# A graph layer on one core: the accumulator filled before the read-back, the attention weights turned after it, eight sets aggregated between its segments

### Which function is being tuned?

```python
xn = layernorm(x)
msgs = edge_weight[:, None] * (xn @ W)[dst]
AHW = segment_sum(msgs, src, num_segments=12500)      # the graph part
x = x + (AHW + b) + linear_attention(xn, Wq, Wkv, Wproj, bproj)
x = x + mixture_of_experts(layernorm(x))              # 8 experts, top 2
```

### What was edited?

The weights, as they come from DRAM, and the two bias rows no longer lie in the tail of the accumulator but in buffers of their own. The bias rows are loaded early and added by GpSimd before its scatter of the lists. ScalarE fills ten pieces of the accumulator behind its last copy of the sorting stage, and the other four once the tile rows are counted, both ahead of the first join. TensorE aggregates sets 0 to 7 behind segments 3 to 10 (before: sets 0 to 4 behind segments 7 to 11, sets 5 to 7 behind the last), and turns the weights after the last segment, through banks 4, 5, 7 and 4 (before: behind segment 4, through banks 0 to 3). VectorE takes its set turns 1 and 2, 3 to 5, and 6 behind its first three parts and turn 7 behind the last (before: 1, then 2 to 4, then 5 to 7 behind the second, the third and the last).

```diff
@@ -102,7 +102,8 @@
     WEIGHT_FIRST = CONTEXT_FIRST + CONTEXT_SETS * PAIRS
     MIX_FIRST = WEIGHT_FIRST + SETS
     MIX_END = MIX_FIRST + MIX_SETS * PAIRS
-    AHEAD_SETS = 5
+    AHEAD_SETS, AHEAD_SEG = RING, 3
+    EARLY_FILL = 10
     XG = 8
     XGROUPS = -(-NB // XG)
     assert MIX_END < TSETS and TSETS * SET <= TC and 2 * PAIRS == NB and PAIRS % 2 and RING == 2 * SETS
...
@@ -229,8 +232,6 @@
         acc_flat = acc[:, :, :].rearrange("p b c -> p (b c)")
         LENT = NB // 7 - 3
         lent = acc_flat[:, 7 * LENT * CR:NB * CR]
-        w_nat = lent[:, 0:8 * C].rearrange("p (a c) -> p a c", c=C)
-        bias_in = lent[:, 8 * C:10 * C].rearrange("p (a c) -> p a c", c=C)
         iota_tile = lent[:, 10 * C:10 * C + TC]
         past_tile = lent[:, 10 * C + TC:10 * C + TC + TC // 2].bitcast(BF16)
         assert 10 * C + TC + TC // 2 <= 21 * CR
...
@@ -512,6 +515,8 @@
             sp.dma_start(block_dram.rearrange("(s p j) -> p s j", p=P, j=P),
                          block_a[:, :, :].rearrange("p (s h) j -> p s (h j)", h=2)).then_inc(s_block_dram, 16)
             sp.wait_ge(s_block_dram, 16)
+            sp.dma_start(bias_in[:, 0, :], gnn_b.partition_broadcast(P)).then_inc(s_bias, 16)
+            sp.dma_start(bias_in[:, 1, :], mix_bproj.partition_broadcast(P)).then_inc(s_bias, 16)
             for j in range(3, XGROUPS):
                 sp.wait_ge(s_x_read, j - 2)
                 load_group(j)
@@ -547,8 +552,6 @@
             for slot in range(4):
                 sp.wait_ge(s_xt_out[slot], STORED[slot])
                 sp.wait_ge(s_h_out[slot], STORED[slot])
-            sp.dma_start(bias_in[:, 0, :], gnn_b.partition_broadcast(P)).then_inc(s_first_w, 16)
-            sp.dma_start(bias_in[:, 1, :], mix_bproj.partition_broadcast(P)).then_inc(s_first_w, 16)
             for seg in range(RSEG):
                 if seg == 2:
                     sp.dma_start(w_nat[:, 0:2, :], mix_Wq.rearrange("(a p) c -> p a c", p=P)).then_inc(s_wload, 16)
@@ -709,6 +712,8 @@
             def pass_gate():
 
                 pool.sem_inc(s_passed, 1)
+            pool.wait_ge(s_bias, 32)
+            pool.tensor_tensor(bias_row[:, :], bias_in[:, 0, :], bias_in[:, 1, :], ALU.add).then_inc(s_bias_row, 1)
             pool.wait_ge(s_zeroed, 16 * G8)
             for c in range(K):
                 pool.wait_ge(s_placed_out, c + 1)
...
@@ -745,11 +751,6 @@
             steps.settle()
             pool.engine_nop().then_inc(s_late, 1)
 
-
-            pool.wait_ge(s_first_w, 48)
-            steps.done(pool.tensor_tensor(bias_row[:, :], bias_in[:, 0, :], bias_in[:, 1, :], ALU.add))
-            steps.settle()
-            pool.engine_nop().then_inc(s_late, 1)
 
             def gather_set(k):
                 pass_gate()
@@ -956,6 +957,22 @@
                     store_xt(g + 1)
                     copy_h(g + 1)
 
+            def fill_acc(piece):
+                act.activation(acc[:, 7 * piece:7 * piece + 7, 0:C], bias_row[:, :].unsqueeze(1).to_broadcast([P, 7, C]),
+                               ACT.Copy).then_inc(s_acc_made, 1)
+            act.wait_ge(s_bias_row, 1)
+            act.wait_ge(s_hot_w, K)
+            act.wait_ge(s_looked, M)
+            act.wait_ge(s_found, M)
+            for piece in range(EARLY_FILL):
+                fill_acc(piece)
+            act.wait_ge(s_zeroed, 16 * G8)
+            act.wait_ge(s_blank, 16 * N_BLANKS)
+            act.wait_ge(s_proj, PAIRS)
+            act.wait_ge(s_tile_psum, -(-TC // 512))
+            for piece in range(EARLY_FILL, NB // 7):
+                fill_acc(piece)
+
 
             found_bf = found[:, :, :].rearrange("p t w -> p (t w)").bitcast(BF16).rearrange("p (t c) -> p t c", c=PIECES)
             def join(seg):
@@ -967,13 +984,10 @@
             def copy_weights():
                 for i in range(4):
                     act.wait_ge(s_wt_psum, i + 1)
-                    ps = bank[i][:, :].rearrange("p (k a n) -> p k a n", k=KC, a=2)
+                    ps = bank[[4, 5, 7, 4][i]][:, :].rearrange("p (k a n) -> p k a n", k=KC, a=2)
                     into = [w_cat[:, :, 2 * C:3 * C], w_cat[:, :, 0:C], w_cat[:, :, C:2 * C], wp_t[:, :, :]][i]
                     act.activation(into.rearrange("p k (a n) -> p k a n", a=2), ps, ACT.Copy).then_inc(s_wt, 1)
 
-            def fill_acc(piece):
-                act.activation(acc[:, 7 * piece:7 * piece + 7, 0:C], bias_row[:, :].unsqueeze(1).to_broadcast([P, 7, C]),
-                               ACT.Copy).then_inc(s_acc_made, 1)
             join(0)
             for seg in range(RSEG):
                 if seg + 1 < RSEG:
@@ -981,13 +995,7 @@
                 act.wait_ge(s_back_psum, seg + 1)
                 act.activation(found_bf[:, seg * P:(seg + 1) * P, :],
                                bank[4 + seg % 2][:, :].rearrange("p (c t) -> p t c", c=PIECES), ACT.Copy).then_inc(s_back_out, 1)
-                if seg == 1:
-                    act.wait_ge(s_late, 3)
-                if seg == 6:
-                    copy_weights()
-                for piece in range(2 * seg - 2, 2 * seg):
-                    if 0 <= piece < NB // 7:
-                        fill_acc(piece)
+            copy_weights()
 
 
             def split_k(unit, first=False):
@@ -1259,20 +1267,19 @@
                 last.then_inc(s_agg, 1)
 
             def turn_weights():
-                pe.wait_ge(s_tile_row, -(-TC // 512))
                 pe.wait_ge(s_wload, 16 * 3)
                 for i in range(4):
+                    if i == 3:
+                        pe.wait_ge(s_wt, 1)
                     for k in range(KC):
                         for a in range(2):
-                            last = nc.tensor.transpose(bank[i][:, (k * 2 + a) * P:(k * 2 + a + 1) * P],
+                            last = nc.tensor.transpose(bank[[4, 5, 7, 4][i]][:, (k * 2 + a) * P:(k * 2 + a + 1) * P],
                                                        w_nat[:, 2 * i + a, k * P:(k + 1) * P], ident[:, :])
                     last.then_inc(s_wt_psum, 1)
             join(0)
             for seg in range(RSEG):
                 if seg + 1 < RSEG:
                     join(seg + 1)
-                if seg == 5:
-                    turn_weights()
                 pe.wait_ge(s_joined, seg + 1)
                 if seg >= 2:
                     pe.wait_ge(s_back_out, seg - 1)
@@ -1280,15 +1287,16 @@
                     last = nc.tensor.matmul(bank[4 + seg % 2][:, c * P:(c + 1) * P], joined[:, seg % 2, :, c],
                                             ident_bf[:, :], start=True, stop=True)
                 last.then_inc(s_back_psum, 1)
-                if RSEG - 1 - AHEAD_SETS <= seg < RSEG - 1:
-                    if seg == RSEG - 1 - AHEAD_SETS:
-                        pe.wait_ge(s_wt, 4)
-                    aggregate(seg - (RSEG - 1 - AHEAD_SETS), seg - (RSEG - 1 - AHEAD_SETS), True)
-            for k in range(AHEAD_SETS, RING):
-                aggregate(k, k, True)
+                if AHEAD_SEG <= seg < AHEAD_SEG + AHEAD_SETS:
+                    if seg == AHEAD_SEG:
+                        pe.wait_ge(s_tile_row, -(-TC // 512))
+                    aggregate(seg - AHEAD_SEG, seg - AHEAD_SEG, True)
             pe.wait_ge(s_back_out, RSEG)
             pe.wait_ge(s_fetch_f, 1)
             nc.tensor.transpose(bank[6][0:FETCHED, 0:P], fetch_f[:, :], ident[:, :]).then_inc(s_fetch_psum, 1)
+            pe.wait_ge(s_joined, RSEG)
+            turn_weights()
+            pe.wait_ge(s_wt, 4)
 
 
             pe.wait_ge(s_late, 2)
@@ -1809,7 +1817,7 @@
                     hot_words(m * STEP + c, made, between)
 
 
-            dve.wait_ge(s_late, 2)
+            dve.wait_ge(s_late, 1)
             V.tensor_scalar(past_tile[:, :], iota_tile[:, :], tiles_f[:, 2:3], None, ALU.is_ge).then_inc(s_past, 1)
             def select_tile(k, j):
                 return V.tensor_scalar(select[:, k % 2, j, :], iota_n[:, :], records[:, k * SET + j, 1:2].bitcast(F32),
@@ -1851,6 +1859,7 @@
                         at = steps.mark()
                 added.then_inc(s_added, 1)
 
+            dve.wait_ge(s_late, 2)
             for nth, (a, b) in enumerate(PARTS):
                 dve.wait_ge(s_back_out, b)
                 if nth:
@@ -1885,18 +1894,15 @@
                     dve.wait_ge(s_late, 2)
                     select_set(0)
                     select_set(1)
-                elif nth == 1:
                     dve.wait_ge(s_acc_made, NB // 7)
-                    set_turn(1)
-                elif nth == 2:
-                    for k in range(2, AHEAD_SETS):
-                        set_turn(k)
+                for k in (range(1, 3), range(3, 6), range(6, 7), range(0))[nth]:
+                    set_turn(k)
             dve.wait_ge(s_records, len(PARTS))
             steps.done(V.tensor_copy(fetch_f[:, 0:SP_FETCHED], records[:, SP_TILE:SP_TILE + (SP_FETCHED - 1) * SP_SPAN * SET + 1:SP_SPAN * SET, 0]))
```

(11 more changed lines are left out.)

### What does the profiler show before the change?

The page is one execution under the profiler, slowest core; times in us unless marked ns, Lnnn a source line. Parts: engine busy times, 40 slices in busy tenths (PEclk is TensorE's granted clock), DMA queues, the critical chain, the costliest instruction groups (busy, mean ns, idle before and its releaser), DMA issues. The chain is left out here.

```text
span 3809.8 us, 70900 instructions
## 1 busy us (share of the span) xinstructions
PE 2769.5 (73%) x16407; PEld 2275.1 (60%) x16408; DVE 2526.5 (66%) x6338; ACT 635.4 (17%) x1335; POOL 2461.2 (65%) x2387
## 2 busy tenths in 40 slices
PE   1457676577777776667666777666654999999998
PEld 1346666366556565555555555555432888888887
DVE  8999998355555555777777777777683544454444
ACT  8212222311111110000000000000032221122221
POOL 0047777477777777777777777777717378744444
PEclk9988778789999999998889888998877999999999
DMA  5957775644444444444444444444382455544443
GB/s 174 303 165 233 227 220 156 205 121 125 127 127 124 127 124 128 130 131 127 129 130 130 130 130 131 131 125 129 112 251 105 78 119 121 111 79 72 72 72 56
DMA packets 357535, 522.47 MB, mean 137 GB/s; under 512 B 59192, under 2 KB 278332, under 8 KB 357180
## 3 DMA queue, kind: packets, MB, share of 16 engines
q0 software_dynamic: 128832, 269.87, 28.1%
q1 hardware_dynamic: 172947, 191.01, 16.6%
q10 hardware_dynamic: 55401, 57.82, 4.9%
HBM read 378.21 MB, written 140.28 MB: 136 GB/s over the span
## 5 line engine op out<-in xcount | busy, mean ns | idle before, releaser
L757 POOL DMA_INDIRECT message<-h_table,records x1616 | 1552.3, 961 | 526.0 <-issue 508.1
L1258 PE MATMUL bank<-message,select 128*128 128x256 f32 x3232 | 925.6, 436 | 593.7 <-issue 306.9
L1258 PEld LDWEIGHTS bank<-message,select 128*128 128x128 f32 x3232 | 666.3, 215 | 811.1 <-issue 420.9
L1815 DVE TENSOR_SCALAR select<-iota_n,records 128x128 f32<-128x128 f32 x1660 | 595.7, 359 | 513.8 <-PE bank L1258 483.9
L1823 DVE TENSOR_TENSOR acc<-acc,bank 128x256 f32 x1660 | 683.0, 411 | 9.6 <-PE bank L1258 6.3
L801 POOL DMA_INDIRECT out<-acc,row_of x224 | 350.9, 1566 | 359.3 <-DVE acc L2235 234.8
L718 POOL DMA_INDIRECT lists<-placed,dest_i x300 | 351.0, 1170 | 316.3 <-ACT placed L934 222.6
L1498 PE MATMUL bank<-w,acc 128*128 x1792 | 407.6, 381 | 8.1 <-DVE acc L2219 7.8
L1485 PE MATMUL bank<-fx_t,acc 128*128 128x256 f32 x1792 | 408.1, 381 | 1.6 <-ACT fx_t L1078 1.6
L1485 PEld LDWEIGHTS bank<-fx_t,acc 128*128 128x128 f32 x1792 | 342.3, 191 | 49.2 <-issue 2.1
L1498 PEld LDWEIGHTS bank<-w,acc 128*128 128x128 f32 x1792 | 333.0, 191 | 51.1 <-issue 10.0
(11 more groups left out here) (315 smaller groups left out, 3405.0 us busy)
## 6 DMA issues: line engine op xcount, KB each, us to landing
fetched<-h_table SPq DMA_DIRECT2D x3200, 1.0 KB
fetched<-h_table ACTq DMA_DIRECT2D x2432, 1.0 KB
rows<-block_dram SPq DMA_DIRECT2D x75, 514.5 KB
acc<-x_sorted SPq DMA_DIRECT2D x112, 260.0 KB, 2.8
message<-h_table,records POOLq DMA_INDIRECT x1616
xt_in<-xt_dram SPq DMA_DIRECT2D x98, 256.0 KB
x_sorted<-blank_rows ACTq DMA_DIRECT2D x42, 390.0 KB
lists<-zeros_list SPq DMA_DIRECT2D x8, 1664.0 KB, 15.2
```

What stands on the lines that cost most here:

```text
L757: pool.indirect_dma_start(out=message[:, k % SETS, j, :], out_offset=None, in_=h_table, in_offset=Offset(ap=records[:, k * SET + j, 0:1], ...
L1258: last = nc.tensor.matmul(ps, select[:, slot % 2, j, :], rows_of, start=True, stop=True)
L1815: return V.tensor_scalar(select[:, k % 2, j, :], iota_n[:, :], records[:, k * SET + j, 1:2].bitcast(F32), records[:, k * SET + j, 2:3].bit ...
```

### How fast was the old version?

| what | us |
|---|---|
| median of three runs | 3810.78 (3808.42 to 3811.88) |
| the profiled execution | 3811.51, span 3809.8 |
| busy in the span: TensorE, VectorE, GpSimd, ScalarE | 2769.5, 2526.5, 2461.2, 635.4 |
| first read-back transfer issued, last segment copied out | 679.85, 756.33 |
| first and last gather of messages issued | 700.95, 2763.5 |
| DMA busy share, 700 to 720 and 740 to 760 us | 0.92, 0.41 |
| ScalarE busy in 660 to 680, 700 to 720, 720 to 740 us (20 us each) | 0.00, 16.80, 16.55 |

### What was expected?

The prediction took GpSimd's gathers to bound the kernel from 780 to 2760 us. Of 17.5 us of excess stops before that, 3 us would stay, so 14.5 us less gave 3796 us, range 3790 to 3804.

### Faster or slower?

The kernel needs nearly the same time, 0.48% less.

The changed kernel takes 3789.58 us (median of 6 runs, 3786.25 to 3794.89) against 3808.46 us for the kernel before (6 runs, 3805.74 to 3811.88): ratio 0.9952, 95% interval 0.994 to 0.9965, so 18.3 us faster by the ratio (13.3 to 22.9) and clear of noise. The median lies 0.4 us under the predicted 3790 to 3804; set against the 3810.78 us from which that range was made, the ratio gives 3792.5 us, inside it. The two profiled executions differ by 21.6 us (spans 3809.8 and 3788.2).

A forecast was written before the change was run, and what follows sets the result against it.

The forecast's parts named there:

- GpSimd's pace bounds the stretch from 780 to 2760 us: 780 to 2760 us: GpSimd issues 1518 gathers, 1.27 us each; the end moves by as much as its gathers come forward.
- Stops of 17.5 us, of which 3 stay, 14.5 us won: GpSimd before 780 us: three stops, 17.5 us too long; two go, 3 us stays before the thirteenth set's gathers.
- The first gather as early as before: ScalarE before the first gather: four late fills end near 692 us, when its first copy is due; nothing or half a microsecond.
- the forecast half microsecond: Upper size given for what the four late fills, ending near 692 us, cost at ScalarE's first copy.
- The chain behind the read-back: Read-back ends near 751 us, VectorE's records near 758, weight turn near 762, set 8 by 764: 3 us lost.
- Which part of the change removes which stop: GpSimd's stops: first set behind segment 3 and adds no longer waiting for the fill remove stops one and two.
- The way to the slower side: Read-back: late messages hold TensorE's aggregations and the next joins; read-back 30 us later, set 8 13 us later, 3824 us; slower: 0.04.

### Why was the prediction right, and where it was off?

The changed kernel is 18.3 us faster (ratio 0.9952, 0.994 to 0.9965). The main cause: GpSimd, whose gathers pace two thirds of the kernel, reaches its steady pace earlier. The 49th gather starts at 761.05 us instead of 781.48, 14.2 us of it from stops that are gone and 6.0 us from an earlier first gather. The forecast was 3796 us, 14.5 us less than the 3811 of before, in the range 3790 to 3804; measured were 3789.58, or 3792.5 when the ratio is applied to that 3811. The way and the main term were right; the rest of the gain came from a term that the sum had at nothing.

- GpSimd's pace bounds the stretch from 780 to 2760 us: right. 1519 gathers now fill the 1919 us that 1518 filled before, with the same busy and idle time. The 20.4 us at its start are 21.0 us at the last gather (2763.46, now 2742.48) and 21.6 in the span. What the step passed over is that this stretch itself varies: 1975 to 1982 us over eight profiled executions. The medians differ by 18.9 us and the profiles by 21.6, which this variation allows. Over the changed kernel and six variants of it, the place of the 49th gather agrees with the gain in time within 3.2 us, less than the uncertainty of each gain.
- Stops of 17.5 us, of which 3 stay, 14.5 us won: right, and the main term. A stop of 1.16 us had been left out; measured were 18.4 us of stops before, 4.1 after, 14.2 won. The forecast put the late first set down to its wait for the turned weights. That wait was 0.96 us; with the fill early and the old order it was gone and the first stop was 13.61 us, so the place of the set behind segment 7 made it late.
- The first gather as early as before, since the late fills end when ScalarE's first copy is due: this step failed. The first gather came 6.0 us earlier, 5.0 when counted from the scatter's end. The main term that the sum lacked is the two loads of the bias rows: they stood ahead of the read-back in SyncE's queue, and the change moved them away. With the rows loaded once more in that place the first join came 9.3 us after the scatter's end, as before the change, instead of 6.2, and the first gather 3.5 us later. The other 1.5 us came with TensorE's clock: the second join ran at the higher one (1.90 us, granted clock 1.00) where it had run at the lower (3.59 us, 0.50). The change is not shown to have won these, and they may be luck: with the eight sets two segments later, a program that is the same up to there, the join took 3.59 us again and the first gather came 1.7 us later. The fills themselves did cost more than the forecast half microsecond: the first join was done at 687.0 us and ScalarE took it up at 689.1. No harm of it shows: TensorE had the second join to do until 690.2 us in any case, and with those fills moved back the time stayed within 0.4 us (3789.94).
- The chain behind the read-back, with set 8 aggregated by 764 us: right in kind, 4 us too late. The last records were made at 753.3 us (forecast 758) and set 8 was done at 760.25, as the read-back had begun 4 us earlier; 1.8 us of this too hang on the clock, since set 8 took 1.99 us here and 3.78 in three kernels that are nearly the same. That this chain and not the first set now decides was shown twice: with all eight sets two segments later a stop of 2.45 us came in front, the last one became 1.05 us shorter, and the time was 3788.87 us; and with 13 us of additional weight turning in it the last stop grew from 4.42 to 17.00 us. How much of that growth reaches the end stayed open (6.5 us measured, uncertainty 7).
- Which part of the change removes which stop: half right. The order of the sets removes the first stop: without it, but with all else, that stop was 13.61 us. But the stops behind it came from the fill. This holds for the last one too: it did end on the last records, as the forecast said, but these were late because VectorE, held by the fill, let two aggregations inside the read-back wait 2.5 and 2.4 us. With the early fill and the old order these stops were gone but for 0.36 us, the read-back took 57.0 us from first join to last, and the kernel took 3794.05 us; with the fill back in its old place as well VectorE waited 16.03 us for it, the read-back took 63.6 us, and the kernel took 3799.08. By ratios the gain builds up as 8.0 us from early loads and own buffers, 6.1 more with the early fill, 4.2 more with the new order of sets and weights. In the profiles' places of the 49th gather these are 4.1, 6.7 and 8.6 us. In the places each part counts. In the times only the first part, the first two together and the whole are clear of noise, and no ranking of the parts is shown.
- The way to the slower side, joins held up by messages that land late: it didn't come about. From the first join to the last the read-back took 59.8 us (684.18 to 743.93), before 63.9 (688.32 to 752.18). One of the eight aggregations shows a wait in it, of 0.35 us; with the last four fills moved, the first set did wait 3.85 us for messages, and the read-back took 61.4 us. The 13 us that the forecast gave for this way fit the 49th gather (781.48 us before), not set 8, which had been done at 775.1 us.

### What carries over to other kernels?

When one engine paces a long stretch, list where it stands still before that stretch and what ends each pause; the pauses summed gave that part of the gain to 0.3 us, two misses of about 1 us in it having cancelled, which was luck. Then look for what else may bring its first instruction forward: a small load ahead of a large one in the same queue belongs to the sum. And a wait inside an in-order stream can cost more than its own length when transfers are issued from behind it: two waits of 2.5 us on TensorE were part of a read-back that took 6.7 us longer (63.6 against 57.0 us). And a profile is one execution: two pieces of 1.7 and 1.8 us in this one hung on the clock that TensorE happened to have, so check such pieces in the profiles of near variants before crediting them to the change.

### What did the runs show of the hardware?

Loads that spread one row of 1 KB over 128 partitions were slow for their size here. Profile of DMA in the run with the bias rows loaded once more, 676 to 700 us in 40 slices:

```profile
DMA  0000233342699999999999998696999999999304
GB/s 0 14 0 0 70 91 58 48 58 44 205 311 364 387 384 377 346 358 352 353 352 355 345 350 259 125 148 137 346 387 382 372 283 331 369 372 355 96 32 96
```

From 678.4 to 682 us the engines moved 44 to 91 GB/s at a busy share of 0.2 to 0.4, and only then the 350 GB/s of the read-back; the kernel before shows the same rates (39 to 89 GB/s) in that place, and the changed kernel, without the loads there, doesn't. Two loads of 128 KB each cost the transfer behind them 3.1 us. This agrees with the Trainium skill, "DMA: Bandwidth & Descriptors", section "Queues, rings and completion order", by which each DMA engine takes the descriptors of one issuing engine's queue in order; that the rate is low for such a load is this case's measurement, and why it is low is not shown.

The eight join matmuls of a segment, 512 columns each, took 3.60 us at the lower clock (granted 0.50, 1.2 GHz) and 1.90 us at the higher. The clock rose during the read-back's first segments at different moments in nearly equal programs: from 688 to 692 us it was 1.00 in the changed kernel, 0.59 with four fills moved, and 0.57 with the eight sets two segments later, where the program up to there is the same. TensorE had stood still for 24 us ahead of the read-back in all three. In the kernel before the clock stayed at 0.50 until 704 us. The Trainium skill, "TensorE: Matmul & The Clock Gate", section "Wait — 56ns, not 53.3ns?", gives 426.7 ns from start to start for 512 columns at the lower clock and 215.7 ns at the higher; the trace agrees within some 10%: 3.60 / 8 = 0.45 and 1.90 / 8 = 0.24 us, where a row runs to the end of its last matmul.

The add of the two bias rows, moved ahead of the scatter, took 135 times as long. Timeline of GpSimd, kernel before and kernel after:

```profile
685.33 0.72 POOL L750 TENSOR_TENSOR bias_row<-acc 128x256 f32<-128x256 f32 x1 [2.74 <-DMA acc<-in_L_mix_bproj]
```

```profile
29.65 97.00 POOL L716 TENSOR_TENSOR bias_row<-bias_in 128x256 f32<-128x256 f32 x1 [19.30 <-DMA bias_in<-in_L_mix_bproj]
```

Between 29 and 127 us VectorE was busy without a gap (98.00 of 98 us) with 119 tensor_tensor instructions, which read two operands from SBUF. In all seven kernels with the early add it took 95.5 to 97.4 us and ended at 126.6 to 126.8 us. In all seven it ended beside the same instruction of VectorE, which took 0.80 to 0.82 us there and 0.25 in the kernel before, where GpSimd has no such instruction. Timeline of VectorE, kernel after:

```profile
125.97 0.81 DVE L1580 TENSOR_TENSOR rank_a<-rank_a,same 128x208 bf16<-128x208 bf16 x1
```

The Trainium skill, "SBUF — State Buffer", section "🔬 SBUF: two separate sides", says of the port pair shared by VectorE and GpSimd that one instruction locks it for its whole length, on VectorE's side also one with two SBUF inputs against a GpSimd instruction that reads SBUF, while the other "fully blocks". This trace agrees in kind, and shows GpSimd's instruction held over 119 instructions of VectorE in turn. VectorE lost about half a microsecond to it. GpSimd lost nothing, because it had nothing else to do until 230 us.
